# GRU recurrence: low parts of two products from a three-entry scan, and the next weights split in pieces half as long

### What is the reference?

```python
def step(h, xs):
    xzt, xrt, xht = xs
    z = jax.nn.sigmoid(xzt + h @ U_z + vz)
    r = jax.nn.sigmoid(xrt + h @ U_r + vr)
    hh = jnp.tanh(xht + r * h @ U + vh)
    h_new = (1.0 - z) * h + z * hh
    return (h_new, h_new)
_, out_t = jax.lax.scan(step, h0, xs)
```

### What was edited?

The reset gate is written beside the states, so that states hold three entries per element (0, state, gate); the fresh factors are held as (0, candidate, scaled z), and the terms as (-1, 0, high part). A `tensor_tensor_scan` over the 24 entries computes `value = value * factor - term` in turn: the entry of the factors leaves the product minus the high part. It replaces the full-precision reset product and both subtractions. The full-precision fresh product stays, since the state needs it. The weights of the third layer are split in pieces of 128 columns in eight steps of sixteen, and not of 256 in four.

```diff
@@ -1621,16 +1621,19 @@
         V1 = sb("v_parts", [2 * 32 + B, 3 * D], BF16)
         pick = sb("pick_batch", [2 * 32 + B, CH, B], BF16)
 
-        HS = sb("states", [P, 8 * CH + 1, 2, B])
+        HS = sb("states", [P, 8 * CH + 1, 2, B, 3])
         HP = sb("state_parts", [P, 2, 2, B], F16)
 
         KP = sb("kept_parts", [P, 2, 2, B], F16)
         KEEP = sb("kept", [P, 2, B])
-        ZP = sb("fresh_parts", [P, 2, 2, B], F16)
+        ZP = sb("fresh_terms", [P, 2, B, 3], F16)
+        ZL = sb("fresh_low", [P, 2, B, 3], F16)
+        Z3 = sb("fresh_factors", [P, 2, B, 3])
         ZN = sb("fresh", [P, 2, B])
-        RP = sb("reset_parts", [P, 2, 2, B], F16)
-        RH = sb("reset_state", [P, 2, B])
-        R, Z, ZC, ZS, CAND = (sb(name, [P, 2, B]) for name in ("r_gate", "z_gate", "z_left", "z_scaled", "candidate"))
+        RP = sb("reset_terms", [P, 2, B, 3], F16)
+        RL = sb("reset_low", [P, 2, B, 3], F16)
+        Z, ZC = (sb(name, [P, 2, B]) for name in ("z_gate", "z_left"))
+        CAND, ZS = Z3[:, :, :, 1], Z3[:, :, :, 2]
         WN = sb("next_weights", [P, 2, NEXT // 2])
         PS = ctx.enter_context(nc.psum_tensor("gate_sums", [P, 2, 3, 512], F32))
 
@@ -1640,7 +1643,7 @@
         prep, v_mm, v_ready, v_clear = sem("gru_prep"), sem("v_mm"), sem("v_ready"), sem("v_clear")
         r_mm, z_mm, n_mm = sem("r_mm"), sem("z_mm"), sem("n_mm")
         r_ready, z_ready, n_ready = sem("r_ready"), sem("z_ready"), sem("n_ready")
-        ra_ready, rh_ready, rb_ready = sem("ra_ready"), sem("rh_ready"), sem("rb_ready")
+        ra_ready, rb_ready = sem("ra_ready"), sem("rb_ready")
         zs_ready, keep_ready = sem("zs_ready"), sem("keep_ready")
         ka_ready, kb_ready, za_ready, zn_ready, zb_ready = (
             sem("ka_ready"), sem("kb_ready"), sem("za_ready"), sem("zn_ready"), sem("zb_ready"))
@@ -1669,7 +1672,7 @@
                     sp.dma_start(WN[:, half, :], w_next[:, half * NEXT // 2:(half + 1) * NEXT // 2]).then_inc(next_in[half], 16)
                 with sp.Fori(0, NEXT_BLOCKS - 1) as i:
                     for half in range(2):
-                        sp.wait_ge(next_split, i * 8 + half * 4 + 4)
+                        sp.wait_ge(next_split, i * 16 + half * 8 + 8)
                         sp.dma_start(WN[:, half, :], w_next[:, bass.ds(i * NEXT + NEXT + half * NEXT // 2, NEXT // 2)]
                                      ).then_inc(next_in[half], 16)
 
@@ -1710,21 +1713,21 @@
 
                 def share(out, g, value, last=False):
 
-                    parts, part = value
+                    part, columns = value
                     for m in range(2):
                         w = slice(g * D + m * P, g * D + m * P + P)
                         for k in range(2):
                             for u in range(2 - part):
-                                mm = pe.matmul(out[:, m, :], U[:, u, k, w], parts[:, part, k, :],
+                                mm = pe.matmul(out[:, m, :], U[:, u, k, w], columns[:, k, :],
                                                start=False, stop=last, skip_group_check=True)
                     return mm
 
                 def kept(r_out, at):
 
                     pe.wait_ge(ka_ready, at)
-                    share(r_out, 1, (KP, 0))
+                    share(r_out, 1, (0, KP[:, 0, :, :]))
                     pe.wait_ge(kb_ready, at)
-                    share(r_out, 1, (KP, 1))
+                    share(r_out, 1, (1, KP[:, 1, :, :]))
 
                 def some(half, a, z):
 
@@ -1742,19 +1745,19 @@
                             pe.wait_ge(x_split, 4 * (s // CH + 2))
                         some(half, first, first + EARLY)
                     pe.wait_ge(za_ready, at)
-                    share(r_out, 1, (ZP, 0))
+                    share(r_out, 1, (0, ZP[:, :, :, 2]))
                     pe.wait_ge(zb_ready, at)
-                    share(r_out, 1, (ZP, 1), True).then_inc(r_mm, 1)
+                    share(r_out, 1, (1, ZL[:, :, :, 2]), True).then_inc(r_mm, 1)
                     pe.wait_ge(ha_ready, at)
-                    share(z_out, 0, (HP, 0))
+                    share(z_out, 0, (0, HP[:, 0, :, :]))
                     pe.wait_ge(hb_ready, at)
-                    share(z_out, 0, (HP, 1), True).then_inc(z_mm, 1)
+                    share(z_out, 0, (1, HP[:, 1, :, :]), True).then_inc(z_mm, 1)
                     if following:
                         some(half, first + EARLY, first + EARLY + LATE)
                     pe.wait_ge(ra_ready, at)
-                    share(n_out, 2, (RP, 0))
+                    share(n_out, 2, (0, RP[:, :, :, 2]))
                     pe.wait_ge(rb_ready, at)
-                    share(n_out, 2, (RP, 1), True).then_inc(n_mm, 1)
+                    share(n_out, 2, (1, RL[:, :, :, 2]), True).then_inc(n_mm, 1)
                     if s + 1 < S:
                         kept(gate((s + 1) // CH % 2, 1)[:, (s + 1) % CH, :, :], at + 1)
 
@@ -1772,19 +1775,24 @@
                     for s in range(BODY):
                         half, t = s // CH % 2, s % CH
                         act.wait_ge(r_mm, i * BODY + s + 1)
-                        act.activation(R[:], gate(half, 1)[:, t, :, :], ACT.Sigmoid, scale=1.0 / SUMS).then_inc(r_ready, 1)
+                        act.activation(HS[:, s, :, :, 2], gate(half, 1)[:, t, :, :], ACT.Sigmoid, scale=1.0 / SUMS).then_inc(r_ready, 1)
                         act.wait_ge(z_mm, i * BODY + s + 1)
                         act.activation(Z[:], gate(half, 0)[:, t, :, :], ACT.Sigmoid, scale=1.0 / SUMS)
                         act.activation(ZC[:], gate(half, 0)[:, t, :, :], ACT.Sigmoid, scale=-1.0 / SUMS).then_inc(z_ready, 1)
                         act.wait_ge(n_mm, i * BODY + s + 1)
-                        act.activation(CAND[:], gate(half, 2)[:, t, :, :], ACT.Tanh, scale=1.0 / SUMS).then_inc(n_ready, 1)
+                        act.activation(CAND, gate(half, 2)[:, t, :, :], ACT.Tanh, scale=1.0 / SUMS).then_inc(n_ready, 1)
 
             @block.vector
             def _(dve):
-                dve.memset(HS[:, 0, :, :], 0.0).then_inc(h_ready, 1)
+                dve.memset(HS[:, :, :, :, 0:2], 0.0).then_inc(h_ready, 1)
                 dve.memset(HP[:], 0.0).then_inc(ha_ready, 1)
                 dve.memset(KP[:], 0.0).then_inc(ka_ready, 1)
-                dve.memset(ZP[:], 0.0).then_inc(za_ready, 1)
+                for terms in (RP, ZP):
+                    dve.memset(terms[:, :, :, 0], -1.0)
+                    dve.memset(terms[:, :, :, 1], 0.0)
+                dve.memset(Z3[:, :, :, 0], 0.0)
+                dve.memset(ZL[:], 0.0)
+                dve.memset(ZP[:, :, :, 2], 0.0).then_inc(za_ready, 1)
                 dve.sem_inc(prep, 1)
                 dve.sem_inc(hb_ready, 1)
                 dve.sem_inc(kb_ready, 1)
@@ -1871,50 +1879,55 @@
 
                 def split_next(block, n):
 
-                    half, piece, low = n // 4, n // 2 % 2, n % 2
-                    a = piece * NEXT // 4
-                    src = WN[:, half, a:a + NEXT // 4]
+                    half, piece, low = n // 8, n // 2 % 4, n % 2
+                    a = piece * NEXT // 8
+                    src = WN[:, half, a:a + NEXT // 8]
                     at = i * (BODY // N * NEXT) + block * NEXT + half * NEXT // 2 + a
-                    high, rest = (piece_of(w, at, NEXT // 4) for w in next_parts)
+                    high, rest = (piece_of(w, at, NEXT // 8) for w in next_parts)
                     if low:
-                        dve.wait_ge(next_split, i * (BODY // N * 8) + block * 8 + n)
+                        dve.wait_ge(next_split, i * (BODY // N * 16) + block * 16 + n)
                         dve.tensor_tensor(rest, src, high.bitcast(F32), ALU.subtract).then_inc(next_split, 1)
                     else:
                         if piece == 0:
                             dve.wait_ge(next_in[half], i * (BODY // N * 16) + block * 16 + 16)
                         dve.tensor_copy(high, src).then_inc(next_split, 1)
 
+                def low_part(low, factors, terms, ready):
+
+                    out, by, less = (t.rearrange("p m b n -> p (m b n)") for t in (low[:], factors, terms[:]))
+                    dve.tensor_tensor_scan(out, by, less, 0.0, ALU.mult, ALU.subtract).then_inc(ready, 1)
+
                 def add_states(block, k):
 
                     xs = XT[:, k, bass.ds(i * BODY * B + block * N * B, N * B)].rearrange("p (t b) -> p t b", b=B)
-                    states = HS[:, block * N + 1:block * N + N + 1, k, :]
+                    states = HS[:, block * N + 1:block * N + N + 1, k, :, 1]
                     dve.scalar_tensor_tensor(xs, states, undo, xs, ALU.mult, ALU.add).then_inc(x_added, 1)
 
                 for i in range(S // BODY):
                     for s in range(BODY):
                         block = s // N
                         at = i * BODY + s + 1
-                        old, new = HS[:, s, :, :], HS[:, s + 1, :, :]
```

(25 more changed lines are left out.)

### What does the profiler show before the change?

One profiled execution on the slowest core, in us unless ns is written; L12 is line 12 of the kernel. 1 busy time (PEld: TensorE's weight loads), 2 busy tenths in 40 slices (PEclk: granted clock), 3 DMA queues, 4 the chain that ended last, 5 costly groups with the idle time before them and its releaser, 6 DMA issues. The chain is left out here.

```text
span 2224.7 us, 77719 instructions
## 1 busy us (share of the span) xinstructions
PE 2064.1 (93%) x31937; PEld 1659.4 (75%) x31937; DVE 1576.7 (71%) x8588; ACT 841.5 (38%) x2979; POOL 0.2 (0%) x4
## 2 busy tenths in 40 slices
PE   6799957855999999999999999999899999899998
PEld 3423226744999999999999999999777777678887
DVE  5856486666888888888888888887565655665665
ACT  2387644563222222222222222222222222265664
POOL 0000000000000000000000000000000000000000
PEclk9899978985555555555555555555599999999999
DMA  2000100001000000000000000000100000021320
GB/s 103 8 1 1 39 1 12 1 1 54 13 14 9 13 13 10 12 13 13 9 13 13 9 13 13 4 4 4 40 1 1 1 1 0 2 76 38 114 76 38
DMA packets 25596, 44.58 MB, mean 20 GB/s; under 512 B 4244, under 2 KB 17172, under 8 KB 24984
## 3 DMA queue, kind: packets, MB, share of 16 engines
q1 hardware_dynamic: 25240, 39.62, 5.5%
HBM read 37.52 MB, written 2.10 MB: 18 GB/s over the span
## 5 line engine op out<-in xcount | busy, mean ns | idle before, releaser
L1718 PE MATMUL gate_sums<-reset_parts,u_parts 128*128 128x4 f16 x6144 | 279.6, 170 | 2.8 <-DVE reset_parts L1900 0.9
L1718 PE MATMUL gate_sums<-fresh_parts,u_parts 128*128 128x4 f16 x6144 | 279.0, 169 | 2.0 <-DVE fresh_parts L1914 0.9
L1718 PEld LDWEIGHTS gate_sums<-fresh_parts,u_parts 128*128 128x128 f16 x6144 | 236.2, 106 | 50.1 <-DVE fresh_parts L1914 2.0
L1698 PE MATMUL gate_sums<-x_parts,w_x_parts 128*128 128x64 bf16 x2304 | 267.6, 230 | 0.0
L1775 ACT ACTIVATE r_gate<-gate_sums 128x8 f32<-128x8 f32 x512 | 90.6, 177 | 442.9 <-PE gate_sums L1718 442.9
L1718 PEld LDWEIGHTS gate_sums<-reset_parts,u_parts 128*128 128x128 f16 x6144 | 237.1, 106 | 27.7 <-DVE reset_parts L1900 4.7
L1718 PE MATMUL gate_sums<-state_parts,u_parts 128*128 128x4 f16 x6144 | 253.9, 168 | 0.0
L1718 PE MATMUL gate_sums<-kept_parts,u_parts 128*128 128x4 f16 x6144 | 245.9, 168 | 0.0
L1718 PEld LDWEIGHTS gate_sums<-state_parts,u_parts 128*128 128x128 f16 x6144 | 222.2, 105 | 0.0
L1718 PEld LDWEIGHTS gate_sums<-kept_parts,u_parts 128*128 128x128 f16 x6144 | 203.5, 105 | 18.1
L1780 ACT ACTIVATE candidate<-gate_sums 128x8 f32<-128x8 f32 x512 | 90.6, 177 | 215.4 <-PE gate_sums L1718 215.4
(11 more groups left out here) (465 smaller groups left out, 4018.0 us busy)
## 6 DMA issues: line engine op xcount, KB each, us to landing
e_weights_raw<-in_l SPq DMA_DIRECT2D x16, 1024.0 KB, 7.4
next_weights<-in_l SPq DMA_DIRECT2D x28, 256.0 KB, 2.7
x_tokens<-in_x SPq DMA_DIRECT2D x1, 2048.0 KB, 12.2
qkv<-in_l SPq DMA_DIRECT2D x2, 1024.0 KB, 6.3
next_raw<-in_l SPq DMA_DIRECT2D x2, 1024.0 KB, 6.7
out_t<-xt SPq DMA_DIRECT2D x2, 1024.0 KB, 3.9
w_ada_sb<-in_l SPq DMA_DIRECT2D x1, 1536.0 KB, 6.7
w_qkv_sb<-in_l SPq DMA_DIRECT2D x1, 768.0 KB, 13.6
```

Source lines behind the costliest of these rows:

```text
L1698: pe.matmul(gate(half, g)[:, :, m, :], Wx[:, wp, k, w], XP[:, half, xp, k, :].rearrange("p (t b) -> p t b", b=B), start=False, stop=False, ...
L1718: mm = pe.matmul(out[:, m, :], U[:, u, k, w], parts[:, part, k, :], start=False, stop=last, skip_group_check=True)
```

### What were the times without the change?

| What | Value |
|---|---|
| median of 3 runs | 2225.09 us |
| the profiled execution: its own time, its span | 2226.46 us, 2224.7 us |
| TensorE matmuls, busy | 2064.1 us (93%) |
| VectorE, busy | 1576.7 us (71%) |
| ScalarE, busy | 841.5 us (38%) |
| GRU bursts on reset, fresh, state, kept parts: busy | 279.6, 279.0, 253.9, 245.9 us (6144 matmuls each) |
| ScalarE idle before the reset gate, ended by TensorE | 442.9 us over 512 steps |
| ScalarE idle before the candidate, ended by TensorE | 215.4 us over 512 steps |

### Faster or slower?

Change in run time: -0.96%.

The changed kernel takes 2203.98 us (median of 4 runs, 2203.08 to 2204.33) against 2225.15 us before (4 runs): ratio 0.9904, 95% interval 0.9887 to 0.9921. It is 21.2 us faster, where 43 were forecast; the time lies near the upper end of the stated range, 2158 to 2208.

What follows compares the result with a forecast made beforehand. The prediction took the recurrence's chain, waiting for late low parts, to bound the kernel: 2225 less 46 us gives 2179, strides uncounted, weight pieces and memset cancelling, shaded to 2182 us; 8 times in 10 between 2158 and 2208.

Steps and rivals of the forecast that it cites:

- What bounds the kernel: In the recurrence, one chain of activation, high part, eight matmuls, low part, four matmuls, next activation, twice in each of 512 steps.
- TensorE's run on x: TensorE's work just ahead of the reset burst, which may bind next; for it the forecast was shaded from 2179 to 2182 us.
- The scan's length: On VectorE, 24 sequential entries instead of 8, at two column times an entry: 0.21 us.
- The scan's start: The scan waits only for the high part, so it starts about 0.195 us behind that part's start instead of 0.28.
- For the strides I count nothing: Interleaved places in the tiles were given no cost in the forecast.
- The term per low part: Each low part ends at 0.40 us instead of 0.45, 0.045 us earlier; twice in 512 steps, 46 us.
- The shorter weight pieces: They run in VectorE's slack and were worth 1 or 2 us.
- The larger memset: The memset of the states, larger after the change, takes back the 1 or 2 us of the shorter weight pieces.
- The rival: A scan of 0.30 us makes each low part 0.045 us later, kernel near 2271 us; chance of slower 0.14.

### Why was the prediction right in its mechanism and too large in its size?

The main cause of the outcome: the scan lets each low part end earlier, by 28 ns and not by the 45 forecast, and the layout that it needs lengthens the operations around it. Measured on one chip: the layout alone took the kernel from 2226.5 to 2244.8 us (+18.3), and the scans in place of the old products and subtractions in that layout took it to 2202.8 (-42.0). Together that is -23.7; the whole change, in runs of its own, measured -21.2. About 7 us stand in both terms: in that layout the old subtractions, too, write at every third place, and the scans write packed.

- **What bounds the kernel** (the chain of activation, high part, matmuls, low part, matmuls, activation): right. With low parts that were ready from the start the changed kernel took 2172.6 us, another 31.3 us less, so the chain still waited for the low part after the change. In each half of a step that is 30 ns: the first matmul on the low part starts 8 ns late, and the one behind it 22 ns later than without a wait. That also shows that TensorE's run on x, named as the next bound, was not yet one: the loop could be shortened by 61 ns a step more.
- **The scan's length**, 0.21 us at two column times an entry: right, 207 to 208 ns. The Trainium skill says on the page "DVE: opcode table, instruction layouts, handler registers and perf-mode slots", section 6, that the built-in scan runs at half throughput. The trace agrees: 24 entries take 40 ns more than 8 columns of an ordinary operation. Only one length was measured, so the time per entry is not shown apart from a longer start.
- **The scan's start**, 0.195 us behind the high part: too early. It was 0.209, 14 ns later, twice a step, which is 14 us of 512 steps. Half of it is the high product, which takes 174 ns in the new layout and not 167. The rest is the hand-over from one VectorE operation to the one that waits for it, for which 28 ns were put: it measured 34 to 36 ns from the end of the high product to the start of the scan. The trace of the kernel before has it already: 278 - 84 = 194 ns from the start of a 160 ns product to the start of the subtraction that waits for it, so 34 ns.
- **"For the strides I count nothing"**: this is the step that failed, with the hand-over beside it. Writing every third place made each activation on the chain 4 ns longer and each high product 7 ns (before the reset product the shorter weight pieces gave the 4 back). That is 11 ns twice a step, or 11 us, of which the later start above already holds 7. The layout alone cost 18.3 us, more than that, since there the old subtractions also write every third place (174 ns and not 167, 7 us in all).
- **The term per low part**, 0.045 us earlier: it measured 0.028 and 0.027 (69 less 41, and 70 less 43 ns), and 6 ns were lost again between tanh and fresh product. The sum is 49 ns a step, not the 90 forecast. Of the 41 ns between them the strides make about 20 (14 in the two high products, 6 between tanh and fresh product), the hand-over 14, and rounding 6: the forecast's own terms, 0.28 + 0.167 less 0.195 + 0.21, give 0.042 and so 43 us where it had 46.
- **The shorter weight pieces**, 1 to 2 us: 2.8 us of the loop in the trace of the kernel before with the shorter pieces alone, whose time was 0.9993 of before (0.9984 to 1.0003); 1.1 us beside the scan. Right in size, and too small to see in the time.
- **The larger memset**, expected to take 1 or 2 us back: not shown. With the layout alone, which has it, the first reset gate came at 539.0 us as before.
- **The rival**, a scan of 0.30 us that would slow the kernel: did not occur.

On strides the Trainium skill has a price on the page "Vector Engine (DVE) Microarchitecture Reference", section 5.2: on long rows of 32-bit words, a stream that hops at every element runs at some 1.7 to 2.5 ns a column instead of 1.05. An estimate from it for eight columns is 5 to 12 ns. The trace agrees where an operation writes at every third place (7 ns for float16); where one only reads there it does not, since the page's price for a hopping source is as high and the runs show 0 to 2 ns on eight columns and 0.25 ns a column on 128. There the measurement decides.

What stays open: how the 7 ns divide between the float16 write and the reads. The old full-precision product, which reads both factors at every third place and writes packed, took 161 ns against 160, so most of it lies with the write; no run changed the write alone. Nor is it known why the first reset gate came at 540.7 us in one trace and at 539.6 in the one with the scan alone. The 1.7 us by which it came later than before are part of the difference between 24.8 us in the loop and 21.2 in the time; another 1.3 are that the profiled execution of the kernel before (2226.46 us) lay above its median.

### What carries over to other kernels?

In a chain of operations on eight columns, a few nanoseconds on every link count as much as an operation saved: here a layout that added 4 to 7 ns to an operation took back about 11 us of some 35 that the scans would have brought without it, an estimate (the 42.0 above less the 7 that stand in both terms). Before an operation is fused by interleaving its operands, cost the others on the chain that must now write into the interleaved places, and measure that layout by itself with the old operations. For the start of a dependent operation take the interval between two starts from a row, together with the length of the operation that it waited for.

### What did the runs show of the hardware that was not expected?

- Every third place costs a small operation a few nanoseconds where it is written, and hardly any where it is read. On eight columns VectorE took 174 ns and not 167 with a float16 output, 162 to 163 and not 158 with a float32 one (the states), and ScalarE 181 and not 177. With such reads alone it took 161 and not 160 (both factors), and 167 in both layouts (one operand). On 128 columns the addition that reads the states at every third place takes 377 ns, and 345 before: a quarter of a nanosecond a column.
- A burst of matmuls that had to wait for its operand lost time behind its first one. In the recurrence, at a granted clock of 0.50, the second matmul of such a burst started 46 to 48 ns after the first, and the later ones 26 to 28 ns apart; on low parts that were ready from the start the gap was 26.
- The addition behind the fresh scan (it writes the state's high part) shows 141 ns, where the same addition behind a subtraction shows 159 in the kernel before and with the layout alone. Why is open.
